# Result rows of a spectral stage in four stores per pair, and the mask filled behind the scaling

## What was changed

In `spectral_apply` the stores of a pair go out as four transfers (one for each residue of the partition number, all five units of a row together) after the last of the three copies, instead of twelve in three groups. The copies read PSUM in the order of the buffer and write the buffer in sequence. One semaphore counts the stores instead of three. The rows of the pair before are loaded back at the start of a pair's turn on SyncE instead of at its end. In the last pair SyncE stores the units after banks 0 and 1 alone; ScalarE stores the last single rows at the start of the next block, where SyncE also loads the last rows. The buffer `yc` is now declared for both blocks, at the same address. In `spectral_forward` VectorE's memset of the mask and the four small sums come after the call that scales the rows, not before it.

```diff
@@ -837,6 +837,7 @@
             norm.dve_centre(dve)
             norm.dve_invert(dve)
 
+            norm.dve_scale(dve)
             then(dve.memset(mask[:], 1.0))
             for i in range(N_OPT):
                 v = dve.tensor_reduce(reach[:, i:i + 1], hard[:, 0:i + 1], AX_X, ALU.add)
@@ -844,7 +845,6 @@
                     v.then_inc(step, 1)
                     count[0] += 1
             then(v)
-            norm.dve_scale(dve)
             lo = 0
             for i in reversed(range(N_OPT)):
                 hi = T // FRACS[i]
@@ -883,38 +883,38 @@
             flat[first + many:first + many + few].rearrange("(f p e) -> f p e", f=QUAD, e=EH))
 
 
-def store_rows(eng, dram, yc, i, bank, out):
+def store_units(eng, dram, yc, i, out):
 
     h, n = divmod(i, NS)
-    units, singles = kept_rows(dram, h)
-    u = YB * n + 2 * bank
+    units, _ = kept_rows(dram, h)
+    count = YB if n < NS - 1 else YB - 1
     for f in range(QUAD):
-        if bank < 2:
-            eng.dma_start(units[u:u + 2, f].rearrange("u p e -> p u e"), yc[f:128:QUAD, 2 * bank:2 * bank + 2, f]).then_inc(out, 16)
-        elif n < NS - 1:
-            eng.dma_start(units[u, f], yc[f:128:QUAD, YB - 1, f]).then_inc(out, 16)
-        else:
-            eng.dma_start(singles[f], yc[f:RG * len(SINGLES):QUAD, YB - 1, f]).then_inc(out, 16)
+        eng.dma_start(units[YB * n:YB * n + count, f].rearrange("u p e -> p u e"), yc[f:128:QUAD, 0:count, f]).then_inc(out, 16)
+
+
+def store_singles(eng, dram, yc, h, out):
+
+    _, singles = kept_rows(dram, h)
+    for f in range(QUAD):
+        eng.dma_start(singles[f], yc[f:RG * len(SINGLES):QUAD, YB - 1, f]).then_inc(out, 16)
 
 
 def stored(i):
 
-    return 16 * QUAD * (i + 1)
-
-
-def load_rows(eng, dram, ys, i, rows_in):
-
-    h, n = divmod(i, NS)
+    return 16 * QUAD * (i + 1 + (i >= NS - 1))
+
+
+def load_rows(eng, dram, ys, h, s, rows_in):
+
     units, singles = kept_rows(dram, h)
     half = slice(h * EH, (h + 1) * EH)
-    for s in DONE_AFTER[n]:
-        if s < CHUNKS:
-            rows = units[4 * s:4 * s + 4].rearrange("u f (g w r) e -> r (u f g) w e", g=GROUPS, r=2)
-        else:
-            rows = singles.rearrange("f (g w r) e -> r (f g) w e", g=len(SINGLES), r=2)
-        count = rows_used(s) // 2
-        for r in range(2):
-            eng.dma_start(ys[r * count:(r + 1) * count, s, :, half], rows[r]).then_inc(rows_in[s], 16)
+    if s < CHUNKS:
+        rows = units[4 * s:4 * s + 4].rearrange("u f (g w r) e -> r (u f g) w e", g=GROUPS, r=2)
+    else:
+        rows = singles.rearrange("f (g w r) e -> r (f g) w e", g=len(SINGLES), r=2)
+    count = rows_used(s) // 2
+    for r in range(2):
+        eng.dma_start(ys[r * count:(r + 1) * count, s, :, half], rows[r]).then_inc(rows_in[s], 16)
 
 
 IDFT_LOADS = 3 + 2 * len(SINGLES)
...
         uc = tab[:, 0:2 * SMAX // QUAD].rearrange("c (n q) u -> c n q u", n=2)
-        yc = m.at("yc", [128, YB, QUAD, EH], AT_PX)
         gp = m.psum("gp", GB)
         yp = m.psum("yp", 3)
-        g_made, g_act, g_dve, y_made, y_act, y_dve, applied = m.sems("g_made g_act g_dve y_made y_act y_dve applied")
+        g_made, g_act, g_dve, y_made, y_dve, applied = m.sems("g_made g_act g_dve y_made y_dve applied")
         uc_in = m.sems("uc_in0 uc_in1")
         block = ctx.enter_context(nc.Block())
 
@@ -973,23 +972,27 @@
             sp.dma_start(w[:], dram["w_conv"]).then_inc(w_in, 16)
             sp.dma_start(bias[:], dram["b_conv"]).then_inc(w_in, 16)
             for i in range(PAIRS):
-                sp.wait_ge(y_act, 2 * i + 1)
-                store_rows(sp, dram, yc, i, 0, y_out[0])
+                if i:
+                    sp.wait_ge(y_out, stored(i - 1))
+                    h, n = divmod(i - 1, NS)
+                    for group in DONE_AFTER[n]:
+                        load_rows(sp, dram, ys, h, group, rows_in)
+                if i == NS:
+                    sp.wait_ge(g_made, NS * 2 * NQ)
+                    load_inverse(sp, dram, idft, idft_in)
                 sp.wait_ge(y_dve, i + 1)
-                store_rows(sp, dram, yc, i, 1, y_out[1])
-                sp.wait_ge(y_act, 2 * i + 2)
-                store_rows(sp, dram, yc, i, 2, y_out[2])
+                if i < PAIRS - 1:
+                    sp.wait_ge(y_act, 2 * i + 2)
+                    store_units(sp, dram, yc, i, y_out)
+                    if i == NS - 1:
+                        store_singles(sp, dram, yc, 0, y_out)
+                else:
+                    sp.wait_ge(y_act, 2 * i + 1)
+                    store_units(sp, dram, yc, i, units_out)
                 if i + 2 < PAIRS:
                     n = (i + 2) % NS
                     sp.wait_ge(applied, 2 * i + 2)
                     sp.dma_start(uc[:, i % 2, 0:SPANS[n]], kept_table(dram, n)).then_inc(uc_in[i % 2], 16)
-                if i == NS:
-                    sp.wait_ge(g_made, NS * 2 * NQ)
-                    load_inverse(sp, dram, idft, idft_in)
-                if i:
-                    for bank in range(3):
-                        sp.wait_ge(y_out[bank], stored(i - 1))
-                    load_rows(sp, dram, ys, i - 1, rows_in)
 
         @block.tensor
         def _(pe):
@@ -1066,14 +1069,14 @@
 
             def results(i, bank):
                 if i:
-                    eng.wait_ge(y_out[bank], stored(i - 1))
+                    eng.wait_ge(y_out, stored(i - 1))
                 if bank == 2:
                     eng.wait_ge(applied, 2 * i + 2)
                 else:
                     eng.wait_ge(y_made, 2 * i + bank + 1)
                 ys_ = min(2, YB - 2 * bank)
-                copy(yc[:, 2 * bank:2 * bank + ys_].rearrange("p y f e -> p y e f"),
-                     yp[:, bank, 0:ys_ * QUAD * EH].rearrange("p (y e f) -> p y e f", y=ys_, f=QUAD)).then_inc(y_taken, 1)
+                copy(yc[:, 2 * bank:2 * bank + ys_],
+                     yp[:, bank, 0:ys_ * QUAD * EH].rearrange("p (y e f) -> p y f e", y=ys_, f=QUAD)).then_inc(y_taken, 1)
 
             for q in range(mine, NQ, 2):
                 matrices(0, q)
...
         acc = inv
-        inv_ok, masked, restored, conv_ok, framed = m.sems("inv_ok masked restored conv_ok framed")
+        inv_ok, masked, restored, conv_ok, framed, singles_out = m.sems("inv_ok masked restored conv_ok framed singles_out")
         block = ctx.enter_context(nc.Block())
 
         @block.sync
         def _(sp):
-            for bank in range(3):
-                sp.wait_ge(y_out[bank], stored(PAIRS - 1))
-            load_rows(sp, dram, ys, PAIRS - 1, rows_in)
+            sp.wait_ge(units_out, 16 * QUAD)
+            load_rows(sp, dram, ys, HALVES - 1, CHUNKS - 1, rows_in)
+            sp.wait_ge(singles_out, 16 * QUAD)
+            load_rows(sp, dram, ys, HALVES - 1, CHUNKS, rows_in)
             load_experts(sp, dram, w1a, w1_in, range(W1_PARTS[0] // W1_STEP))
             load_experts(sp, dram, w1b, w1_in, range(W1_PARTS[0] // W1_STEP, W1_LOADS), W1_PARTS[0] // W1_STEP)
             sp.wait_ge(restored, 2 * B)
@@ -1173,6 +1177,8 @@
 
         @block.scalar
         def _(act):
+            act.wait_ge(y_act, 2 * PAIRS)
+            store_singles(act, dram, yc, HALVES - 1, singles_out)
             norm.act_squares(act)
             norm.act_roots(act)
 
...
@@ -1494,6 +1500,7 @@
         mat = [m.at(f"mat{h}", [128, 2, EH, C], at, BF16) for h, at in enumerate((AT_R1, AT_R2))]
         tab = m.at("tab", [128, NF // QUAD, UC], AT_TAB)
         ys = m.at("ys", [128, ROW_SETS, 2 * B, C], AT_Q)
+        yc = m.at("yc", [128, YB, QUAD, EH], AT_PX)
         idft = m.at("idft", [128, ROW_SETS, 2, HALF], AT_R1)
         part = m.at("part", [128, QUARTERS, HALF], AT_R1 + 21952)
         w = m.at("w", [128, TAPS, C], AT_Q + 14336)
@@ -1507,7 +1514,7 @@
 
         parts_stored, hats_in, tab_out, idft_in, w_in, gate_in = m.sems("parts_stored hats_in tab_out idft_in w_in gate_in")
         mat_in = m.sems("mat_in00 mat_in01"), m.sems("mat_in10 mat_in11")
-        y_out = m.sems("y_out0 y_out1 y_out2")
+        y_act, y_out, units_out = m.sems("y_act y_out units_out")
         rows_in = [m.sem(f"rows_in{i}") for i in range(ROW_SETS)]
         w1_in = [m.sem(f"w1_in{i}") for i in range(W1_LOADS)]
         w2_in = [m.sem(f"w2_in{i}") for i in range(W2_LOADS + 2)]
```

More of the change, by code:

```diff
@@ L933, in load_inverse, with spectral_apply @@
                           dram["idft"][first + rows:first + rows + QUAD, n]).then_inc(idft_in, 16)
-def spectral_apply(nc, dram, hats, mat, mat_in, tab, tab_out, ys, y_out, idft, rows_in, idft_in, w, bias, w_in,
+def spectral_apply(nc, dram, hats, mat, mat_in, tab, tab_out, ys, yc, y_act, y_out, units_out, idft, rows_in, idft_in, w, bias, w_in,
                    gate, gate_in):
@@ L1103, in load_experts, with inverse_and_conv @@
         eng.dma_start(w1[:, to:to + W1_STEP], dram["w1"][:, of:of + W1_STEP]).then_inc(w1_in[i], 16)
```

(6 more changed lines are left out.)

## The computation

```python
x = x + l1_conv(ln_c(x), W0)                  # minus the sum of |w - patch|, 3x3 taps
t = tokens(x)                                 # 784 positions x 128 channels
t = t + stu(ln_t(t), sigma, phi, M_u, M_phi_plus, M_phi_minus)   # spectral filters, one of 4 options
x = images(t)
x = x + conv3x3(ln_c(x), weights) + bias
t = tokens(x)
t = t + experts(ln_t(t), gate_w, weight1, weight2)               # 64 experts, top 8 positions each
```

## The kernel as it stood

| | us |
|---|---|
| measured, median of 2 runs | 1230.87 (1165.98 and 1295.77) |
| profiled execution, time | 1149.57 |
| its span, slowest core (core 2) | 1147.6 |
| spans of the eight cores | 1122.4 to 1147.6 |
| TensorE matmul busy | 1096.1 (96%) |
| VectorE / ScalarE busy | 897.6 (78%) / 869.1 (76%) |
| TensorE busy, 850 to 950 us (in `spectral_apply`) | 100.00 of 100.00 |
| mean granted TensorE clock, slowest core / fastest core | 0.960 / 0.986 |
| TensorE busy, 1040 to 1148 us, and clock there, core 2 | 98.12 of 108.00, at 0.78 |

### Profiler output for the unedited kernel

One profiled execution on the slowest core, in us unless ns is written; L12 is line 12 of the kernel. 1 busy time (PEld: TensorE's weight loads), 2 busy tenths in 40 slices (PEclk: granted clock), 3 DMA queues, 4 the chain that ended last, 5 costly groups with the idle time before them and its releaser, 6 DMA issues. The chain is left out here.

```text
span 1147.6 us, 27976 instructions; the slowest of 8 cores (1122.4 to 1147.6 us)
## 1 busy us (share of the span) xinstructions
PE 1096.1 (96%) x12601; PEld 612.2 (53%) x12601; DVE 897.6 (78%) x1077; ACT 869.1 (76%) x805; POOL 9.4 (1%) x112
## 2 busy tenths in 40 slices
PE   7998999999999999999999999989899999699898
PEld 4554556554554554555654545555566666445543
DVE  6999999899999999999999999646566666311311
ACT  5999999999999999999999999734466666300210
POOL 1000000000000000000000000000000000000010
PEclk8999999999999999999999999999899999877778
DMA  6000001400003000003000001737712242199456
GB/s 171 2 23 23 2 1 41 87 2 1 2 2 93 11 2 2 1 2 75 29 2 2 1 2 47 155 89 212 167 49 59 78 137 82 24 302 339 172 172 234
DMA packets 35630, 83.15 MB, mean 72 GB/s; under 512 B 17364, under 2 KB 21814, under 8 KB 33494
## 3 DMA queue, kind: packets, MB, share of 16 engines
q1 hardware_dynamic: 35224, 80.97, 24.5%
q10 hardware_dynamic: 288, 0.40, 0.1%
HBM read 70.68 MB, written 10.67 MB: 71 GB/s over the span
## 5 line engine op out<-in xcount | busy, mean ns | idle before, releaser
L716 PE MATMUL a_acc<-a_diff,a_selectors 128*32 128x378 f32 (+3 forms) x8704 | 695.5, 479 | 17.5 <-ACT a_diff L487 11.1
L487 ACT ACTIVATE a_diff<-s_fp,a_neg 128x1512 f32<-128x1512 f32 (+2 forms) x388 | 550.4, 2438 | 4.1 <-PE a_acc L716 4.0
L716 PEld LDWEIGHTS a_acc<-a_diff,a_selectors 128*32 128x32 f32 x8704 | 372.4, 110 | 338.5 <-issue 200.2
L622 DVE TENSOR_SCALAR a_diff<-a_z,a_w 128x1458 f32<-128x1458 f32 (+2 forms) x532 | 493.7, 992 | 9.1 <-PE a_acc L716 8.1
L1065 DVE COPY bm_gf<-bm_gp 128x480 f32<-128x480 f32 (+3 forms) x220 | 125.1, 611 | 67.4 <-PE bm_gp L1006 66.4
L1092 ACT ACTIVATE bm_gf<-bm_gp 128x480 f32<-128x480 f32 (+1 forms) x220 | 112.5, 565 | 82.7 <-PE bm_gp L1006 82.7
L487 ACT ACTIVATE a_diff<-a_z,a_neg 128x1512 f32<-128x1512 f32 (+2 forms) x104 | 150.5, 1535 | 6.1 <-DVE a_z L303 4.2
L634 DVE SCALAR_TENSOR_TENSOR a_diff<-a_z,a_w,a_diff 128x1512 f32<-128x1512 f32 x64 | 114.5, 1790 | 0.7
L1033 PE MATMUL bm_yp<-bm_gf,k_tab 128*32 128x256 f32 x1568 | 107.9, 389 | 3.5 <-issue 3.5
L1006 PEld LDWEIGHTS bm_gp<-k_hats,k_mat 128*128 128x128 bf16 x1280 | 85.6, 98 | 43.4 <-DVE bm_gf L1065 21.8
L1006 PE MATMUL bm_gp<-k_hats,k_mat 128*128 128x160 bf16 (+1 forms) x1280 | 105.9, 234 | 1.7 <-PEq L734 1.5
(11 more groups left out here) (217 smaller groups left out, 421.3 us busy)
## 6 DMA issues: line engine op xcount, KB each, us to landing
k_w1a<-in_w SPq DMA_DIRECT2D x10, 2048.0 KB, 20.5
a_cand<-in_mat SPq DMA_DIRECT2D x4, 2048.0 KB, 16.6
k_mat<-scratch_mat_parts SPq DMA_DIRECT2D x32, 256.0 KB, 11.0
k_tab<-scratch_utab SPq DMA_DIRECT2D x6, 960.0 KB, 5.4
k_w1b<-in_w SPq DMA_DIRECT2D x2, 2048.0 KB, 46.1
k_w2a<-in_w SPq DMA_DIRECT2D x2, 2048.0 KB, 35.9
scratch_utab<-k_tab SPq DMA_DIRECT2D x4, 960.0 KB, 7.4
scratch_mat_parts<-a_mpart SPq DMA_DIRECT2D x4, 768.0 KB, 5.6
```

Of the source, the lines that this page charges most:

```text
L487: act.activation(placed(n, g, t), image(t, source), ACT.Relu, bias=neg[:, t.j, t.tap, g:g + 1]).then_inc(act_tile, 1)
L622: dve.tensor_scalar(placed(n, g, t), image(t), scalar, None, ALU.max).then_inc(dve_tile, 1)
L716: mm = pe.matmul(to, selectors[:, t.j * PER_GROUP:(t.j + 1) * PER_GROUP], at, start=(n == 0), stop=(n == STEPS - 1), skip_group_check=True)
```

## Expected

It took SyncE's last DMA issues, which end the block before TensorE's inverse, as the limit there. Span 1147.6 - 6.5 (handover) - 1 (clock) - 0 (mask) = 1140 us, ratio 0.9935; predicted time 1148 us, range 1130 to 1172.

## Measured

The edit saved 0.85% of the run time.

| | before | after |
|---|---|---|
| median, us | 1151.41 (10 runs) | 1141.40 (11 runs) |
| ratio to before, 95% interval | | 0.9915, 0.9895 to 0.9935 |
| profiled execution, time / span of the slowest core, us | 1149.57 / 1147.6 | 1138.12 / 1136.3 |
| TensorE's idle ahead of the inverse, slowest core, us | 9.81 | 3.40 |
| start of the last matmul that makes filter matrices to start of the inverse, the eight cores, us | 15.0 to 15.4 | 8.8 to 8.9 |

In some executions of either kernel one die or both run at a lower clock and the time is over 1.5% above the fastest, as by their times both runs behind the 1230.87 us given for before were; the medians above are of all runs, the ratio is of the others alone. The change takes 0.85% off, 9.8 us; by the interval it is 7.5 to 12.1 us.

A forecast was written before the change was run, and what follows sets the result against it.

The forecast's parts named there:

- shorter handover: End of the result stores: four loads go earlier, only four stores follow VectorE's last copy; 6.5 us off the path.
- Nothing from the middle pairs: Middle of the result stores: TensorE is busy 50.00 of 50 us, so fewer stores and faster copies are off the path.
- The last loads hide under the inverse: Start of the next block: the last row loads run under the first 40 matmuls of the inverse, as before.
- Nothing from the mask: Before the first transform matmul: TensorE waits 2.11 us for the table's DMA, absorbing what the memset's reorder gives; 0 us.
- The clock term: Behind the idle ahead of the inverse: 10 us ran at 0.80 granted; shorter idle may spare 2 us at most, 1 counted.
- the base of the absolute time: Times before of 1149.6 and 1166.0 us, called undisturbed, from which 1148 us was predicted with ratio 0.9935.
- The way to a slower kernel that it feared: Layer 1's clock falls from about 0.78 to 0.6 over 136 us of matmuls: some 40 us, 1188 us; slower by over 2%: 0.05.

The follow-up runs named there:

- later runs: Six follow-up runs, four on one chip and two on another, of variants and both kernels; the kernel before beside them took 1133.35 and 1132.72 us.

## Afterwards

### Why the prediction was right, and where it was off

The prediction was 1148 us (1130 to 1172), a ratio of 0.9935, from 6.5 us of a shorter handover, 1 us of clock and nothing from the mask. Measured were 1141.4 us and 0.9915 (0.9895 to 0.9935), and in later runs, in which the kernel before took 1132.72 us and not 1151.41, 0.9948 (0.9932 to 0.9965).

- **The main cause, called rightly, is the shorter chain of DMA issues between the last result copy and the end of the block.** TensorE doesn't enter the next block until SyncE has issued its last transfer of the old one, at 0.6 to 0.7 us each. With four stores in place of eight, four more and four loads, its idle there fell from 9.81 to 3.40 us in the slowest cores, and on all eight cores the inverse started 6.2 to 6.5 us sooner behind the last matmul of filter matrices. Put back alone, the old handover took the whole gain away: 0.9996 of before (0.9984 to 1.0009). Put alone into the kernel before, the new one gave 0.9945 and 0.9941 in two calls, and the full change beside the second 0.9948. The size, 6.5 us, came out right to 0.1 us with some luck. Behind VectorE's last copy the way to the inverse shrank from 9.48 to 3.42 us, 6.1 us, since TensorE started 0.8 us behind the last issue, where before it was some 0.4 us. Most of the missing 0.4 us came from the last copy itself, 0.35 us faster, which the sum left out: with the new handover and the old copies the idle fell by 6.1 us, to 3.75. The Trainium skill, Perfetto Trace Analysis, section DMA Optimizations, says that where issuing and not moving data is the limit, it may help to spread DMAs over the engines that can issue them; the trace agrees in that the four single-row stores now take 2.75 us of ScalarE's queue, at a time when ScalarE has nothing else to do, and TensorE's inverse runs on without a gap.
- **Nothing from the middle pairs: right.** The forecast was that fewer stores and faster copies save nothing while TensorE is busy all the time. TensorE shows no gap there for stores or copies. VectorE's copy of 512 columns fell from 1.04 to 0.69 us and ScalarE's from 1.12 to 0.60, and SyncE issues 4 stores instead of 12 in most pairs, and the time didn't move by it: the run with the old handover put back still had all of this and took 0.9996 of before. Only the last such copy is on the path.
- **The last loads hide under the inverse: right.** The row loads left for the next block are issued by 997.72 us on core 6, and TensorE has no wait in the inverse.
- **Nothing from the mask, filled behind the scaling: right.** VectorE has 1.22 us of idle where memset and sums were, as the scaling waits for TensorE, and TensorE's first transform matmul still waits for the table's DMA (2.11 us before, 1.47 us after).
- **The clock term, 1 us for a shorter idle, is of the right order, and its mechanism was only half seen.** Before, all eight cores began the inverse at 0.50, that is 1.2 GHz; after, with 3.4 us of idle, five of eight still did. In the later runs the inverse took, in the mean of the cores, 21.8 us from first to last matmul with the old handover and 21.2 us with the new one: 0.6 us. Between the slowest cores of the first traces it gained nothing (25.8 and 26.0 us). Nine filler calls (18 matmuls), which cut the idle to 1.0 to 1.2 us, made all eight cores run the inverse at 1.00, in 19.6 us; the time was 0.9925 of before (0.9911 to 0.994) in place of 0.9948 (0.9932 to 0.9965), a gain that these intervals don't show beyond doubt. The Trainium skill, TensorE: Matmul & The Clock Gate, Part 1, says that the clock falls to 1.2 GHz when the engine has been idle and that how much cold work follows differs from run to run; the trace agrees with both: behind 8.9 to 9.8 us of idle every core starts at 0.50, and cores with the same 3.2 to 3.4 us start at either level.
- **The failed step is the base of the absolute time.** The prediction named two times as undisturbed, 1149.6 and 1166.0 us, and its 1148 us with the ratio 0.9935 stand on 1155.5 us, between them, without saying why there. The median of before is 1151.4 us, six of its ten times lie at 1147 to 1152 us and 1166.0 is 1.6% above the lowest, and the ratio on the median gives 1144 us. The profiled execution's 1149.6 us was the better base. The way to a slower kernel that it feared, a fall of the clock in the last layer from 0.78 to 0.6, didn't come: the slowest core had 0.79 from 1029 to 1136 us.
- **What stays open are 3.4 us of the first timing's 9.8.** The first theory after the result, that they were clock kept behind the shorter gap, falls as a general account: in the later runs the same shortening of the gap gave 5.9 us with all of its clock. Between the two slowest cores of the first traces the 11.3 us are made up so: start of the filter stage 788.5 and 790.8 us; from the first to the last matmul that makes filter matrices 198.9 and 192.8 us; from there to the inverse 15.4 and 8.9 us; the inverse 25.8 and 26.0 us; the rest 119.0 and 117.8 us. The 6.1 us of the filter stage come from a stall of 3.5 us, which only some cores have, and from the clock behind it, which was at 0.50 to 0.53 for 6 us. On the other cores of the same run the stage took 192.3 to 195.8 us, and later runs with the new handover show stalls as long: chance of one execution, not the change. The medians have to differ by something else as well, and the lower clock of the first timing is the candidate that wasn't tried: in the convolution six of eight cores were at 0.79 to 0.81 before the change and four after it. The 3.4 us are also little more than the noise: by the intervals the first timing's gain is 7.5 to 12.1 us and the later one's 4.0 to 7.7 us.

### What to carry to other kernels

Where engines leave a block together, look at what the DMA-issuing engine still has to issue after the last compute instruction: each issue counts, even if no transfer is waited for. Send what is ready before the last result, merge what waits for it, and leave to the next block, on an idle engine, what only that block needs. Copies and transfers saved elsewhere in a stage that TensorE fills bring nothing, and one run without the last step alone tells the two apart.

### What the runs showed of the hardware

- **Idle of 2.8 to 3.8 us may or may not cost clock.** Three of eight cores stayed at 1.00 behind it through the first 3 us of the inverse in both profiles of the kernel after and in that with 31 filler calls in the old gap, one of eight in each of the two with the handover alone; behind 8.9 to 9.8 us none did, and behind 1.0 to 1.2 us all did. In four cores (two with the handover alone, two with the 31 filler calls) the inverse started at 1.00 and the clock fell to 0.50 only some 1 us later, with TensorE busy.
- **The access order of a copy out of PSUM.** Read in sequence and written in steps of 256 bytes, 128x512 elements took 1.04 to 1.12 us on VectorE and ScalarE; read in steps of 16 bytes and written in sequence, 0.69 and 0.60 us. The Trainium skill, SBUF — State Buffer, in its note on SBUF "cachelines", says that each access to a new 16-byte line of SBUF is penalised, which agrees for the writes, and that PSUM has lines of 8 bytes; the strided PSUM reads here show no such cost, for a copy of 480 elements contiguous on both sides took 0.65 us on VectorE, as much per element.
- **One kernel, two levels 18 us apart.** The kernel before took 1151.41 us in the first timing and 1133.35 us in the later one. In the first the granted clock was at 0.79 to 0.81 on six of eight cores 40 to 60 us behind the start of the inverse; the later profiles, of its variants and of the kernel after, show 1.00 there on all eight, save two cores of an execution that took 1162.47 us. A gain in microseconds goes with such a condition.
- **A stall of TensorE without a wait.** Early in the filter stage some cores stop between two matmuls of one group, and a longer stop costs clock behind it: here 15 like matmuls took 1.21 us before the stall and 2.18 us behind it (timeline of the kernel before, core 2):

```profile
804.47 1.21 PE L1006 MATMUL bm_gp<-k_hats,k_mat 128*128 128x160 bf16 x15
805.61 0.63 PE L1033 MATMUL bm_yp<-bm_gf,k_tab 128*32 128x256 f32 x7
...
809.73 1.44 PE L1033 MATMUL bm_yp<-bm_gf,k_tab 128*32 128x256 f32 x9 [3.49 <-issue]
811.10 2.18 PE L1006 MATMUL bm_gp<-k_hats,k_mat 128*128 128x160 bf16 x15
```

Five of eight cores had it before the change (0.5 to 3.5 us) and five after it (0.5 to 1.4 us). Later profiles with the new handover show up to 3.8 and 4.4 us, so the change didn't remove it. In all of these it stands before the same matmul of the program, the eighth of a group of 16, though it comes at 805 to 812 us by the clock of the core. Its cause wasn't tried. From 806.0 to 809.7 us the core's 16 DMA engines were 0.95 busy, mostly with the data of SyncE's 16 loads for the filter matrices, and one packet of the queue that brings instructions was moved in that time. That TensorE waited for its next instructions would fit the fixed place in the program, but isn't shown; cores without a stall had such a packet too.
